# Turning P, q, k, ckv and x by 32x32 squares on VectorE and on-chip transfers, in a pipeline four rows deep

### Which function is being tuned?

```python
proj = t_emb @ W_ada.T + b_ada                  # scale, shift: one pair per row
h = (x - mu) * rsqrt(var + LN_EPS) * (1.0 + scale) + shift
q = (h @ Wq.T)            # 16 heads of 64
c_kv = h @ Wkd.T          # 256 wide
k, v = c_kv @ Wku.T, c_kv @ Wvu.T               # 4 heads of 64 each
q, k = rope(q), rope(k)
attn = softmax(q @ k.T / sqrt(64))
out = x + (attn @ v) @ Wo.T
```

### What was edited?

TensorE turns nothing any more for a row. VectorE transposes each 32x32 square of a tile, and four transfers within SBUF, each from 32 partitions to all 128, put the squares in place. `x` is normalised in its natural layout by VectorE and then turned in the same way; the second, turned input of `x` is gone. The host permutes weights and tables to match the order in which the squares come out. ScalarE and GpSimd make the high and low parts of ckv, q and h from SBUF. A slot now works on four rows: row i's ckv, its second half of q and its k and v, row i-1's first half of q and its scores, and the P times v and output products of rows i-2 and i-3. The probabilities have two buffers and `v` has two; `ht` stays one buffer, as do `xt`, `kt`, `yt` and `qt`.

```diff
+            def spread(squares, turned, landed):
+                for i in range(NSQ):
+                    sp.dma_start(turned(i), squares[i * SQ:(i + 1) * SQ, :, :]).then_inc(landed, 16)
...
+            def slot(i):                     # SyncE
+                store(i - 4, 0)
+                store(i - 4, 1)
+                load_x(i + 2)
+                spread_k(i - 1)
...
+                load_res(i - 3)
+                load_mod(i + 1)
+                spread_x(i + 1)
+                spread_p(i - 2, 0)
...
+                spread_q(i - 1, 0)
...
+                spread_q(i - 1, 1)
+                spread_p(i - 2, 1)
+                spread_ckv(i)
...
             def ckv_product(b):
+                if live(b):
+                    pe.wait_ge(ht_ready, b + 1)
+                    if again(b):
+                        pe.wait_ge(v_ready, b)
+                    split_product(Cb[:, 0:LATENT], lambda s, k: ht[:, s, k, :], lambda m, k: wkd[:, m, k, :],
+                                  range(KC), KC).then_inc(ckv_done, 1)
...
+            def slot(i, parity):             # TensorE
+                pv_product(i - 3, 1, 1 - parity)
+                out_product(i - 3, 0, 0)
+                if past(i, 1):
+                    q_product(i - 1, 0)
+                ckv_product(i)
+                out_product(i - 3, 1, 0)
+                out_product(i - 3, 0, 1)
+                out_product(i - 3, 1, 1)
+                q_product(i, 1)
+                pv_product(i - 2, 0, parity)
+                scores(i - 1, 0)
+                kv_product(i)
+                scores(i - 1, 1)
...
+            def split_h_hi(b):               # VectorE
+                if live(b):
+                    dve.wait_ge(h_lower, b + 1)
+                    dve.wait_ge(h_upper, b + 1)
+                    if again(b):
+                        dve.wait_ge(ckv_done, b)
+                        dve.wait_ge(q_done[0], b)
+                        dve.wait_ge(q_done[1], b)
+                    dve.tensor_copy(ht[:, 0, :, :].rearrange("p c (i b) -> p i c b", b=SQ), xt[:, :, :, :]
+                                    ).then_inc(h_hi, 1)
...
+            def square_q(b, n):
+                if live(b):
+                    dve.wait_ge(q_added[n], b + 1)
+                    if n == 1:
+                        dve.wait_ge(qt_loaded[0], 64 * (b + 1))
+                    elif again(b):
+                        dve.wait_ge(qt_loaded[1], 64 * b)
+                    dve.transpose(squares_by_token(qsq), q_nat[:, n * N2:(n + 1) * N2]
+                                  .rearrange("p (c r b) -> p c r b", r=NSQ, b=SQ)).then_inc(q_squared[n], 1)
...
+            def slot(i):                     # VectorE
+                if past(i, 1):
+                    split_h_hi(i - 1)
+                square_k(i - 2)
...
+                maxima(i - 3, 1)
+                invert(i - 3, 0)
+                maxima(i - 3, 3)
+                square_p(i - 3, 0)
+                turn_q(i - 2, 0)
+                split_y_lo(i - 4, 1)
+                invert(i - 3, 1)
+                if past(i, 1):
+                    square_ckv(i - 1)
+                square_q(i - 2, 0)
+                turn_q(i - 2, 1)
+                row_stats(i + 1)
+                halves_counted(i + 1)
+                square_q(i - 2, 1)
+                aggregate(i + 1)
...
+                square_p(i - 3, 1)
+                split_kt_lo(i - 2)
...
+                normalise(i + 1)
+                add_residual(i - 4, 0)
+                add_residual(i - 4, 1)
+                square_x(i + 1)
+                modulate_upper(i)
+                maxima(i - 2, 0)
+                split_y_lo(i - 3, 0)
+                turn_k(i - 1)
...
+                maxima(i - 2, 2)
...
+            def split_h_lo(b):               # GpSimd
+                if live(b):
+                    pool.wait_ge(h_hi, b + 1)
+                    part = [ht[:, s, :, :].rearrange("p c (i b) -> p i c b", b=SQ) for s in range(2)]
+                    pool.tensor_tensor(part[1], xt[:, :, :, :], part[0].bitcast(F32), ALU.subtract
+                                       ).then_inc(ht_ready, 1)
```

More of the change, by code:

```diff
@@ L45, in sem, with sems @@
             return ctx.enter_context(nc.semaphore(name))
+        def sems(name, n):
+            return [sem(f"{name}{k}") for k in range(n)]
         wq = sb("wq", [P, PARTS, KC, C], F32R)
+        with ExitStack() as early:
+            ada_w = early.enter_context(nc.sbuf_tensor("ada_w", [P, ADA, C], F32))
         wo = sb("wo", [P, PARTS, KC, C], F32R)
@@ L90, in adaln_gqa_attention @@
+        neg_max = sb("neg_max", [P, KV * PER_KV])
+        sums = sb("sums", [P, KV * PER_KV])
+        inv_sums = sb("inv_sums", [P, KV * PER_KV])
+        pa = sb("pa", [P, 2, PER_KV, P])
+        with ExitStack() as early:
+            ring = early.enter_context(nc.sbuf_tensor("ring", [P, RING, C], F32))
+        pb = sb("pb", [P, 2, PER_KV, P])
+        yt = sb("yt", [P, PARTS, 2, PER_KV, P], F32R)
+        res = sb("res", [P, C])
+        probs = (pa, pb)
         with ExitStack() as early:
@@ L101, in adaln_gqa_attention, with squares @@
         Q_BANK = (A, Bk)
[L102 to L103 removed]
+        S_BANK = (E, F, A, D)
         Y_BANK = (G, H)
[L106 to L119, removed]
+        def squares(ap):
+            return ap.rearrange("p r c b -> p c r b")
@@ L124, in adaln_gqa_attention @@
         mod_loaded = sem("mod_loaded")
[L125 to L128, removed]
+        ada_loaded = sems("ada_loaded", KC)
+        chunk_loaded = sems("chunk_loaded", RING)
         ident_zero = sem("ident_zero")
         ident_ready = sem("ident_ready")
+        half_set = sem("half_set")
+        kt_zeroed = sem("kt_zeroed")
         ada_done = sem("ada_done")
@@ L187, in adaln_gqa_attention @@
+        p_squared = sems("p_squared", 2)
+        pt_loaded = sems("pt_loaded", 2)
+        pv_done = sems("pv_done", 2)
+        y_hi = sems("y_hi", 2)
+        y_ready = sems("y_ready", 2)
+        res_loaded = sem("res_loaded")
+        out_done = sems("out_done", 2)
+        out_added = sems("out_added", 2)
+        out_stored = sem("out_stored")
         per = C // LATENT
-        EARLY_Q = 2
-        CHUNKS = ([("kd", k) for k in range(0, KC, per)] + [("kv", 0)] + [("q", k) for k in range(EARLY_Q)]
-                  + [("ada", k) for k in range(ADA)] + [("q", k) for k in range(EARLY_Q, KC)]
+        CHUNKS = ([("kd", k) for k in range(0, KC, per)] + [("kv", 0)] + [("q", k) for k in range(KC)]
@@ L191, in adaln_gqa_attention @@
                   + [("o", k) for k in range(KC)])
-        SPLIT = [c for c in CHUNKS if c[0] != "ada"]
-        POOLS = [("q", 2), ("q", 3), ("o", 1), ("o", 3)]
-        LOWS = [c for c in SPLIT if c not in POOLS]
+        POOLS = [c for c in CHUNKS if c[0] == "o" and c[1] % 2]
+        LOWS = [c for c in CHUNKS if c not in POOLS]
         def split_done(chunk):
@@ L222, in split_of, with live, past @@
             return lambda part: weight[:, part, k, :]
+        def live(b):
+            return not isinstance(b, int) or 0 <= b < B
         def again(b):
-            return not (isinstance(b, int) and b == 0)
+            return not isinstance(b, int) or b > 0
+        def past(b, row):
+            return not isinstance(b, int) or b > row
         block = ctx.enter_context(nc.Block())
@@ L273, in _ @@
             sp.dma_start(tables[:, :, :], rope).then_inc(const_loaded, 16)
-            late_q = CHUNKS.index(("q", EARLY_Q))
-            load_chunks(CHUNKS[RING:late_q])
-            load_x(1)
[L277 to L280, removed]
+            for k in range(4):
+                load_ada(k)
+            for k in range(4, 7):
+                load_ada(k)
+            spread_x(0)
@@ L281, in _ @@
+            load_x(1)
+            load_ada(7)
+            for n in range(RING):
+                load_chunk(n)
+            for n in range(RING, 8):
+                load_chunk(n)
             sp.wait_ge(mod_ready, 2)
             sp.dma_start(mod_dram, mod_all[:, :, :]).then_inc(mod_stored, 16)
-            load_chunks(CHUNKS[late_q + 2 * RING:])
+            load_x(2)
+            spread_x(1)
+            load_chunk(8)
+            load_chunk(9)
             sp.wait_ge(mod_stored, 16)
[L286 to L290, removed]
@@ L317, in _ @@
+            for i in range(1, 5):
+                slot(i)
+            with sp.Fori(5, B - 2) as i:
+                slot(i)
+            for i in range(B - 2, B + 4):
+                slot(i)
             sp.wait_ge(out_stored, 32 * B)
@@ new lines, in scores @@
+                    for j in range(PER_KV):
+                        e = 2 * p + j // 2
+                        if again(b) and j % 2 == 0:
+                            pe.wait_ge(exp_done[e], b)
+                        for s, m in PASSES:
+                            mm = pe.matmul(S_BANK[e][:, (j % 2) * 2 * P:(j % 2 + 1) * 2 * P],
+                                           qt[:, s, p, :, j], kt[:, m, p, :],
```

(254 more changed lines are left out.)

950 lines of the change are left out of this document (324 added, 626 removed).

### What does the profiler show before the change?

The page is one execution under the profiler, slowest core; times in us unless marked ns, Lnnn a source line. Parts: engine busy times, 40 slices in busy tenths (PEclk is TensorE's granted clock), DMA queues, the critical chain, the costliest instruction groups (busy, mean ns, idle before and its releaser), DMA issues.

```text
span 2299.3 us, 37133 instructions
## 1 busy us (share of the span) xinstructions
PE 2256.2 (98%) x12104; PEld 1822.1 (79%) x12104; DVE 1139.6 (50%) x2452; ACT 859.0 (37%) x3092; POOL 834.3 (36%) x652
## 2 busy tenths in 40 slices
PE   4899999999999999999999999999999999999999
PEld 1688888888888888888888888888888888878887
DVE  4744545445445445445445445445454454454453
ACT  2433333334334334334334333333334343343343
POOL 2543333433432433433433423433334334324331
PEclk9999999999999999999999999999999999999999
DMA  7311111121121121121121121111111211211211
GB/s 276 132 65 64 54 65 55 54 73 52 58 73 50 60 73 50 60 73 50 60 73 46 64 72 47 64 61 55 67 55 55 73 50 60 73 50 60 73 41 42
DMA packets 60636, 154.11 MB, mean 67 GB/s; under 512 B 14800, under 2 KB 14928, under 8 KB 60624
## 3 DMA queue, kind: packets, MB, share of 16 engines
q1 hardware_dynamic: 60624, 153.96, 19.1%
HBM read 119.86 MB, written 34.08 MB: 67 GB/s over the span
## 4 chain that ended last, share of the span: by engine, by line
PE 96%; DVE 2%; DMA 1%; ACT 1%; issue 0%; POOL 0%; SPq 0%; ACTq 0%; DVEq 0%
PE bank_g L352 16%; PE bank_b L352 15%; PE bank_a L352 15%; PE bank_h L352 15%; PE bank_c L352 12%; PE bank_e L412 4%; PE bank_f L412 4%; PE bank_g L437 3%; PE bank_h L437 3%; PE bank_e L424 2%; PE bank_f L424 2%; PE bank_b L397 1%; PE bank_a L397 1%; DMA ring<-in_w_ada 1%; PE bank_d L379 1%; PE bank_d L390 1%
## 5 line engine op out<-in xcount | busy, mean ns | idle before, releaser
L352 PE MATMUL bank_g<-wo,yt 128*128 128x512 f32 x1536 | 397.3, 401 | 0.1
L352 PE MATMUL bank_a<-wq,ht 128*128 128x512 f32 x1536 | 386.1, 401 | 0.0
L352 PEld LDWEIGHTS bank_b<-wq,ht 128*128 128x128 f32 x1536 | 283.4, 188 | 108.0 <-issue 51.1
L352 PE MATMUL bank_b<-wq,ht 128*128 128x512 f32 x1536 | 368.5, 395 | 0.0
L352 PE MATMUL bank_h<-wo,yt 128*128 128x512 f32 x1512 | 356.7, 392 | 0.0
L352 PEld LDWEIGHTS bank_g<-wo,yt 128*128 128x128 f32 x1536 | 274.4, 188 | 102.2 <-issue 51.1
L919 POOL TENSOR_TENSOR rstd<-var_eps,minus_half 128x1 f32<-128x1 f32 x64 | 37.0, 578 | 840.0 <-DVE var_eps L680 840.0
L352 PEld LDWEIGHTS bank_h<-wo,yt 128*128 128x128 f32 x1512 | 283.9, 188 | 62.0
L352 PEld LDWEIGHTS bank_a<-wq,ht 128*128 128x128 f32 x1536 | 279.8, 189 | 55.2
L547 ACT ACTIVATE probs<-bank_e,neg_max 128x128 f32<-128x128 f32 x508 | 179.9, 366 | 344.2 <-DVE neg_max L786 344.2
L935 POOL TENSOR_TENSOR probs<-probs,inv_sums 128x512 f32<-128x512 f32 x254 | 259.2, 1042 | 92.7 <-DVE inv_sums L795 92.7
(11 more groups left out here) (113 smaller groups left out, 3036.5 us busy)
## 6 DMA issues: line engine op xcount, KB each, us to landing
q_nat<-in_x SPq DMA_DIRECT2D x64, 512.0 KB, 3.3
xt<-in_x_t SPq DMA_DIRECT2D x64, 512.0 KB, 3.4
res<-in_x SPq DMA_DIRECT2D x64, 512.0 KB, 4.2
out_y<-res SPq DMA_DIRECT2D x128, 256.0 KB, 2.0
ring<-in_w_ada SPq DMA_DIRECT2D x16, 512.0 KB, 5.1
ring<-in_w_q SPq DMA_DIRECT2D x8, 512.0 KB, 6.5
ring<-in_w_o SPq DMA_DIRECT2D x8, 512.0 KB, 3.7
ring<-in_w_kd SPq DMA_DIRECT2D x2, 512.0 KB, 5.3
```

The lines of the kernel that those rows point to most:

```text
L352: mm = pe.matmul(bank_ap, stationary(s, k), moving(m, k), start=(k == 0 and (s, m) == PASSES[0]), stop=(k == n_k - 1 and (s, m) == PASSES[ ...
```

### What were the times without the change?

| | |
|---|---|
| median of 3 runs | 2299.47 us (2298.49 to 2300.07) |
| span of the profiled execution | 2299.3 us |
| TensorE busy | 2256.2 us, 98% of the span |
| VectorE, ScalarE, GpSimd busy | 1139.6, 859.0, 834.3 us (50%, 37%, 36%) |
| chain that ended last | TensorE 96%, VectorE 2%, DMA 1%, ScalarE 1% |
| mean DMA traffic | 67 GB/s |

### What was predicted before the run?

The prediction took TensorE, 98% busy, to bound the kernel. To 2299 us it added 30 for longer rows, 80 for the clock and 10 for fill and drain: about 2420 us, range 2310 to 2520.

### Did it help?

The kernel now needs 18.2% more time.

The changed kernel takes 2718.18 us (median of 4 runs, 2715.72 to 2720.77) against 2299.77 us for the kernel before on the same chip. The ratio is 1.1818, 95% interval 1.1801 to 1.1835: 18% slower. The profiled execution spans 2715.4 us.

The account below looks back on a forecast made before the run.

Parts of the forecast that it names:

- The turns: On TensorE, removing the 30 turns of a row saves about 3.1 us, so the row would fall to 31.7 us.
- The wait for h: TensorE idles between row i-1's first half of q and row i's ckv product while h is split: some 3.6 us.
- the row comes to 35.3 us: Row on TensorE after removed turns and added wait: 0.5 us over before, 30 us over 62 rows.
- The added work of VectorE, GpSimd and SyncE is off that path; both engines are half idle: Work added on these engines was taken to lie off TensorE's path; no time was put down for it.
- The clock: TensorE's idle time brings four microseconds at half speed, losing 2 us; say 1.3 us a row on average, 80 us in all.
- Fill and drain: Longer filling and emptying of the pipeline at start and end of the kernel: 10 us.

### Why was the prediction right about the direction and too low by 300 us?

**The main cause.** The turns did leave TensorE, and that is worth what was forecast; the time went into round trips through the other engines' fixed orders, which leave TensorE waiting, and into score weights that load slowly. Both are shown: with the steps of VectorE, ScalarE, GpSimd, TensorE and SyncE put in another order and q's weights stored side by side, a kernel with the same 28 transfers and as many squares a row took 2192.5 us instead of 2718.2, 4.7% under the kernel before. The shares do not add up: the storage alone gave 144 us, the first reordering (ready steps ahead of the wait for q) alone 125 us, the two together 186 us, and only the last two moves, ckv's transfers earlier on SyncE's queue and the residual earlier on VectorE, brought the other 340 us. The steps of the first reordering were moved together, and so were the last two, so what each is worth is not shown; nor is what a second buffer for h would have done without any reordering.

The forecast was 2420 us. Its terms make a row of 36.6 us, and the row took 40.94: of the 4.3 us between, 2.7 are the score products and 1.4 the stretch from the first half of q to the output product that needs the low part of y, the attention result, 9.18 us where the terms give 3.6 + 2.85 + 1.3.

**The turns: right.** The prediction put the 30 turns of a row at 3.1 us; the stretches they filled came to 2.87 us. In the kernel of 2192.5 us the row is 32.38 us against 34.80, 2.4 us less, with one wait of 0.70 us left.

**The wait for h: right in place, in size partly by luck, wrong as the measure of the loss.** Row i's ckv product stands behind the first half of row i-1's q while h has one buffer; 3.6 us were forecast and 3.68 measured. The two parts of h were done 3.3 us after that half of q; what the product waited for last, by the trace, was the copy of v on ScalarE, 0.3 us later, and the forecast did not name it. The step "the row comes to 35.3 us" then took this wait for the whole round. The round from the end of that half of q to the low part of y is 9.2 us long, and TensorE has 2.85 us of ckv to do in it at the full clock: about 6.3 us lost a row. With 2.9 us of output work moved into the gap the time stayed at 2718 us, and with 24 matmuls in it whose result nothing uses at 2723 us; both times the output product started 9.3 us after the half of q, now waiting for y.

**"The added work of VectorE, GpSimd and SyncE is off that path; both engines are half idle": this step failed.** VectorE is 50% busy before and after. It loses the time because its program puts the wait for q ahead of maxima that were ready: it stands idle for 10.2 us, and then the maxima, the exponentials on ScalarE, the normalisation on GpSimd, the squares of P and the low part of y run one after another while TensorE waits. ScalarE's program does the same: y's high part comes behind those exponentials, 14 us after the product it reads was done. SyncE issues all on-chip transfers on one queue: each takes about 0.60 us to issue, 28 of them some 17 us of each row, and the four of ckv were last. In the changed kernel TensorE waited only 2.6 us in all for ckv's parts; with the other engines reordered and q's weights side by side it waited 176 us for them, and no longer after the last two moves, which issue those four earlier. A busy share says nothing of such an order.

**The clock: right that it falls, half its size, wrong that it adds.** The prediction charged 1.3 us a row. After the gap, in which TensorE had been idle for 3.68 us, the granted clock was 0.50, the 1.2 GHz level, and the ckv product took 5.43 instead of 2.85 us. With TensorE kept busy in the gap it stayed at 1.00 and the product took 2.88 us, but the kernel took as long as before, since y was not there sooner. The page "TensorE: Matmul & The Clock Gate" of the Trainium skill (What's actually happening) gives those two levels as idle and busy; the trace agrees.

**The score weights: missed.** The prediction put nothing down for them. The new layout puts the 128 weights of a score matmul four fp32 apart. Their load takes about 329 ns instead of 188, at full clock and with the transfers nearly idle (DMA share 0.03), and the 24 products of a row 5.73 instead of 3.00 us. Side by side they load in about 191 ns. The Trainium skill's page "SBUF — State Buffer" (Door 1: The DMA port swizzle) says that SBUF has lines of 16 bytes, and that full speed needs at least two accesses in a line. The trace agrees: q's weights, 16 bytes apart, are slow, and ckv's, 8 bytes apart, take 202 ns, hardly more than the 189 ns before.

**Fill and drain: too small.** 10 us were put down for filling and draining the pipeline; the traces show 30 us more until the fifth row and 23 us more after the last k-and-v product.

### What carries over to other kernels?

When work moves off the bottleneck engine, follow the round from a product through each in-order program it passes to the next product that needs it, and compare its length with the bottleneck's own work inside it; filling the one gap that the trace names only moves the wait if the round is longer. Put ready work ahead of waits in every program, the transfer queue too: the same transfers gave +18% or -4.7% by order and one buffer's layout. And keep a matmul's weights adjacent when a transfer decides their place.

### What did the runs show of the hardware?

The clock's fall can be hidden: with a quarter of the output product in the gap, one row in five or so kept the full clock and took 39.7 us, the others, whose next output quarter ran in 4.4 to 4.6 instead of 3.0 us, 41.1 to 41.5. The mean row was 40.95 us there, 40.97 with the 24 matmuls whose result nothing uses and 40.96 in the changed kernel itself, three different mixes of waits; why the means agree was not found.

A transfer from 32 partitions to 128 took about the same time to issue at 32 KB as at 128 KB. The source view of the changed kernel's issue line gives minimum, median and maximum in ns:

```profile
L229 SPq DMA_DIRECT2D xt<-xsq x256: 542/596/1287, 8.6 to 2584.3; - x128
L229 SPq DMA_DIRECT2D ckvt<-ksq x256: 543/603/1552, 57.0 to 2641.7; - x128
```

VectorE's squares of 512 elements with results four elements apart took 1,103 ns, almost as much as 1,024 elements with results side by side (1,235 to 1,246 ns); with q's results side by side in runs of 32, 512 elements took 691 ns on average in the fastest kernel.
